# Gram products of a convolution stage: four pairs of buffers in a tile of their own

### What does this kernel compute?

```python
x = x + _L0_conv_ref(_ln_c(x), ...)

def _L0_conv_ref(x0, w11, g1, b1, m1, v1, w12, g2, b2, m2, v2, wfc, bfc):
    x = jnp.einsum('bchw,oc->bohw', x0, w11)
    x = jax.nn.relu(_bn(x, g1, b1, m1, v1))
    l1 = jnp.sum(jnp.abs(x), axis=1, keepdims=True)
    x = x / jnp.maximum(l1, L1_EPS)
    iu0, iu1 = np.triu_indices(C, k=1)
    gram = x[:, iu0] * x[:, iu1]
    y = jnp.einsum('bphw,op->bohw', gram, w12)
    y = jax.nn.relu(_bn(y, g2, b2, m2, v2))
    cat = jnp.concatenate((y, x0), axis=1)
    return jnp.einsum('bchw,oc->bohw', cat, wfc) + bfc[None, :, None, None]
```

### What was edited?

The gram buffers get a tile of their own with four pairs of 384 columns, where two pairs lay inside `h1`. Buffer numbers go by k modulo 4, and VectorE waits for the contraction of k - 4 where it waited for that of k - 2. The lists of steps of all engines are as they were.

```diff
+GRAMS = 4
...
         h1 = sb("h1", [128, 4, PIX])
-        gram = h1[:, :, 0:BANK]
+        gram = sb("gram", [128, 2 * GRAMS, BANK])
...
-                    mm = pe.matmul(PS[64 * half:64 * half + 64, Y_BANK[c % 2], 0:BANK], w, gram[:, 2 * (t % 2) + half, :],
+                    mm = pe.matmul(PS[64 * half:64 * half + 64, Y_BANK[c % 2], 0:BANK], w, gram[:, 2 * ((GT * c + t) % GRAMS) + half, :],
                                    start=t == 0, stop=t == GT - 1, skip_group_check=True)
...
-                if n >= 4:
-                    ve.wait_ge(y_mm, n // 2 - 1)
-                ve.tensor_tensor(gram[:, 2 * (t % 2) + half, :], src, amp[:, c, half, :],
+                if k >= GRAMS:
+                    ve.wait_ge(y_mm, k - GRAMS + 1)
+                ve.tensor_tensor(gram[:, 2 * (k % GRAMS) + half, :], src, amp[:, c, half, :],
                                  ALU.mult).then_inc(gram_done, 1)
```

### What did one profiled run look like?

One profiled execution on the slowest core, in us unless ns is written; L12 is line 12 of the kernel. 1 busy time (PEld: TensorE's weight loads), 2 busy tenths in 40 slices (PEclk: granted clock), 3 DMA queues, 4 the chain that ended last, 5 costly groups with the idle time before them and its releaser, 6 DMA issues.

```text
span 283.3 us, 6439 instructions
## 1 busy us (share of the span) xinstructions
PE 266.0 (94%) x2468; PEld 134.3 (47%) x2468; DVE 161.0 (57%) x369; ACT 140.8 (50%) x215; POOL 33.9 (12%) x75
## 2 busy tenths in 40 slices
PE   6899999999988899999999999998999999999993
PEld 6454434336655455666356434323344444444672
DVE  3576896788844485575752448494344444444444
ACT  2460424533535747027622455454556666666671
POOL 6205464600014400000000000000000000000000
PEclk9999999999999999999999999999999999999999
DMA  7807777761000000000005991000957800700010
GB/s 185 302 2 198 198 229 191 234 225 80 0 2 0 3 0 0 2 2 2 0 14 140 223 211 24 2 0 13 204 131 167 169 0 2 187 0 3 0 41 21
DMA packets 11694, 24.16 MB, mean 85 GB/s; under 512 B 2608, under 2 KB 4528, under 8 KB 11536
## 3 DMA queue, kind: packets, MB, share of 16 engines
q1 hardware_dynamic: 9936, 19.26, 26.6%
q0 software_dynamic: 1328, 3.84, 5.4%
q10 hardware_dynamic: 400, 0.66, 0.9%
HBM read 14.79 MB, written 1.33 MB: 57 GB/s over the span
## 4 chain that ended last, share of the span: by engine, by line
PE 74%; DVE 13%; ACT 5%; issue 4%; DMA 2%; DVEq 1%; SPq 0%; ACTq 0%
PE PS L814 20%; PE PS L792 20%; PE PS L756 6%; PE PS L521 5%; PE PS L623 5%; PE PS L575 3%; PE PS L555 3%; PE PS L729 2%; PE PS L612 2%; DMA early<-early_in 2%; PE PS L706 2%; DVE h L1120 2%; PE PS L588 2%; ACT Q L855 1%; DVE D L1301 1%
## 5 line engine op out<-in xcount | busy, mean ns | idle before, releaser
L792 PE MATMUL PS<-N,late 64*64 64x512 f32 (+1 forms) x640 | 71.6, 550 | 0.7 <-ACT amp L935 0.5
L935 ACT ACTIVATE h<-PS,late 128x1024 f32<-128x1024 f32 (+1 forms) x40 | 39.3, 1025 | 29.3 <-PE PS L792 29.3
L935 ACT ACTIVATE amp<-PS,late 128x1024 f32<-128x1024 f32 (+1 forms) x40 | 39.2, 1026 | 29.0 <-PE PS L792 28.9
L792 PEld LDWEIGHTS PS<-N,late 64*64 64x64 f32 x640 | 26.6, 132 | 35.1 <-issue 33.7
L814 PE MATMUL PS<-h,late 64*64 64x512 f32 (+1 forms) x320 | 35.2, 549 | 0.9 <-DVE D L1301 0.9
L814 PE MATMUL PS<-amp,late 64*64 64x512 f32 (+1 forms) x320 | 35.5, 549 | 0.0
L1301 DVE SCALAR_TENSOR_TENSOR D<-PS,late,moved 128x512 f32<-128x512 f32 (+1 forms) x24 | 14.8, 657 | 30.9 <-PE PS L814 23.1
L1301 DVE SCALAR_TENSOR_TENSOR D<-PS,late,gB_odd 128x512 f32<-128x512 f32 x16 | 11.3, 746 | 27.2 <-PE PS L814 27.2
L1307 DVE TENSOR_TENSOR X<-D,X 128x512 f32<-128x512 f32 (+1 forms) x40 | 25.3, 634 | 2.1
L408 POOL DMA_DIRECT2D moved<-amp x40 | 19.8, 499 | 24.5 <-DMA moved<-amp 11.9
L814 PEld LDWEIGHTS PS<-h,late 64*64 64x64 f32 x320 | 13.9, 133 | 17.6 <-issue 14.6
(11 more groups left out here) (152 smaller groups left out, 281.7 us busy)
## 6 DMA issues: line engine op xcount, KB each, us to landing
gB_odd<-gates_hbm SPq DMA_DIRECT2D x4, 1024.0 KB, 13.1
moved<-amp SPq DMA_DIRECT2D x40, 96.0 KB, 3.2
moved<-amp POOLq DMA_DIRECT2D x35, 96.0 KB, 2.9
moved<-gates_hbm SPq DMA_DIRECT2D x4, 512.0 KB, 7.5
moved<-gates_hbm SPq DMA_DIRECT2D x2, 1024.0 KB, 9.1
late<-late_in SPq DMA_DIRECT2D x1, 1860.0 KB, 7.2
moved<-gates_hbm SPq DMA_DIRECT2D x4, 256.0 KB, 5.0
mix<-mix_in SPq DMA_DIRECT2D x1, 949.5 KB, 9.2
```

The source lines that it names most:

```text
L792: mm = pe.matmul(PS[64 * r:64 * r + 64, 2 * ring(n) + half, 0:w], L("w1")[rows, u:u + 64], N[rows, a:a + w], start=True, stop=True, skip_g ...
L935: act.activation(h2[n // 2 % 2][:, 2 * (n % 2):2 * (n % 2) + 2, 0:w], pair(ring(n), w), ACT.Gelu, bias=L("b1")[:, BLOCKS * g + b:BLOCKS * ...
```

### How long did it take before?

| | |
|---|---|
| median of 3 runs | 283.84 us (283.62 to 285.29) |
| the profiled execution's own time | 285.2 us |
| its span in the profile | 283.3 us |
| TensorE busy (matmul) | 266.0 us, 94% of the span |
| VectorE busy | 161.0 us, 57% |
| ScalarE busy | 140.8 us, 50% |
| gram multiplies on VectorE, line 1120, shifts by DMA | 40, 546 ns each |
| gram contractions on TensorE, line 623 | 96 matmuls, 507 ns each, overlapping |

### What was expected?

TensorE was taken to set the pace between 30 and 66 us. Its idle gaps of 0.34, 0.29, 0.46 and 0.24 us make 1.33; 1.1 of that off 283.84 gives 282.7 us, between 281.6 and 283.9 us.

### What happened to the run time?

Change in run time: -0.58%.

The kernel with four pairs took 282.33 us (median of 11 runs, 281.9 to 285.03) against 284.77 us for the kernel before in the same comparison (11 runs). The ratio is 0.9942, with a 95% interval of 0.9914 to 0.9969; that is 0.58% of 284.77, or 1.65 us, with an interval from 0.88 to 2.45 us. The ratio is one of averages. The two medians lie 2.44 us apart, because the times of the kernel before fall into two groups, five from 283.62 to 283.88 us and six from 284.77 to 285.46 us, and the median is the lowest of the upper group. The profiled execution took 282.96 us, with a span of 281.1 us; TensorE was busy for 263.8 us, VectorE for 160.3 us. A gram multiply takes 544 ns and a contraction 505 ns (546 and 507 ns before).

What follows compares the result with a forecast made beforehand.

Steps and rivals of the forecast that it cites:

- Bound by TensorE: Between 30 and 66 us TensorE sets the pace; of VectorE's 2.9 us of waits only TensorE's idle time, 1.33 us, counts.
- The first wait: VectorE's 0.65 us wait for line 623 goes, and with it TensorE's 0.34 us idle for the norm rows behind it.
- The gap of 0.29 us: TensorE's idle time for gram products while VectorE is busy throughout; goes because VectorE enters that stretch 0.65 us earlier.
- The later waits: TensorE's idle gaps of 0.46 and 0.24 us for gram products go, the last perhaps only in part.
- The root chain: It borders on the last TensorE gap and must follow its own TensorE work, so that gap may stay in part.
- VectorE's wait of 1.19 us: This wait for line 623 goes but buys nothing, since TensorE works on without a gap behind it.
- The transfers: Transfers into the slots can only begin earlier; the second mixture's use of its buffer keeps its waits.
- The strongest way to the other side: Gaps only move to the amplitude and norm chain through ScalarE, new tile places cost tenths: 284.1 us; no chance given.

### Why the prediction came out near, and which of its terms were wrong

**The main cause.** The kernel got faster because VectorE may write gram buffers further ahead of the contractions on TensorE, so that TensorE, which sets the pace of this stage, finds its products ready. With the new tile and still two pairs the kernel took 283.48 us against 283.64 us for the kernel before (ratio 0.9989, 0.9961 to 1.0016), and VectorE's four waits for contractions were there as before. With four pairs the whole change measured a ratio of 0.9942 (0.9914 to 0.9969), 1.65 us. With three more matmuls whose results nobody reads at TensorE's start in both kernels (the longer start), four pairs took 282.01 us and the two pairs of before 283.37 us, 1.36 us apart. In their traces the stretch from the norm sums of chunk 1 (line 597) to the first expert matmul (line 706) fell from 58.90 to 57.45 us, by 1.45 us. The 1.65 us of the whole change has an interval from 0.88 to 2.45 us, so it does not contradict these two.

**Bound by TensorE, VectorE's waits worth little in themselves.** The prediction said that of 2.9 us of VectorE's waits only what TensorE then stood idle for would count. That held. The four waits, 0.65, 0.30, 1.19 and 0.76 us, all went, and with some shorter ones that no row marks they brought 1.45 us.

**The first wait.** The prediction took 0.34 us for the norm rows (line 640) and 0.29 us for the contractions behind them, because VectorE would enter its busiest stretch 0.65 us earlier. This step failed: it entered that stretch 0.09 us earlier. The timelines of VectorE, first two pairs and then four, both with the longer start, in which the line-597 matmuls begin at 23.29 and at 22.80 us:

```profile
29.07 1.19 DVE L1120 TENSOR_TENSOR h<-moved,amp 128x384 f32<-128x384 f32 x2 [0.65 <-PE PS L623]
30.17 0.25 DVE L1104 TENSOR_TENSOR rl1rows<-rl1sq,rl1high 128x96 fp32r<-128x96 f32 x1
30.34 0.55 DVE L1126 TENSOR_TENSOR yraw<-PS,yraw 128x384 f32<-128x384 f32 x1
...
31.76 5.62 DVE L1120 TENSOR_TENSOR h<-moved,amp 128x384 f32<-128x384 f32 x11
```

```profile
27.86 1.07 DVE L1121 TENSOR_TENSOR gram<-moved,amp 128x384 f32<-128x384 f32 x2
28.84 0.25 DVE L1105 TENSOR_TENSOR rl1rows<-rl1sq,rl1high 128x96 fp32r<-128x96 f32 x1
29.75 0.56 DVE L1127 TENSOR_TENSOR yraw<-PS,yraw 128x384 f32<-128x384 f32 x1 [0.66 <-PE PS L641]
...
31.18 5.17 DVE L1121 TENSOR_TENSOR gram<-moved,amp 128x384 f32<-128x384 f32 x11
```

The eleven multiplies begin at 31.76 - 23.29 = 8.47 us with two pairs and at 31.18 - 22.80 = 8.38 us with four. Between the old wait and these multiplies VectorE has the scaling of `yraw` to do, which needs TensorE's spread of the norm rows. The 0.65 us that it no longer waited for a buffer it waited for that spread, 0.66 us. TensorE, having had its norm rows early, then stood idle for 0.46 us in front of a contraction. A kernel that ran ahead in chunks 0 and 1 alone kept 0.09 us over the whole stage.

**Inside the busy stretch.** The gap of 0.29 us did go, but not for the reason that the prediction gave. The eleven multiplies took 5.62 us with two pairs and 5.17 us with four, though no wait is marked in either row: with two pairs the buffers held them back between one another. Twice in it about 1.15 us lay between the starts of one pair of multiplies and the next, where 0.94 us lie between them with four. The gap stood in front of the last contraction of chunk 1. Counted from the norm sums of chunk 1, by the starts of single matmuls in the traces, that contraction began at 11.57 us with two pairs and at 11.27 us with four, and the first contraction of chunk 2 at 12.51 and 12.20 us. With the depth in chunks 0 and 1 alone they began at 11.27 and 12.42 us, so the gap moved on by one contraction and the lead fell back to 0.09 us; with the depth from chunk 2 on alone they began at 11.57 and 12.51 us. By the next norm sums TensorE was 0.31 us ahead with four pairs, 0.09 us with the depth in chunks 0 and 1 alone, and 0.01 us with the depth from chunk 2 on alone. This part needs depth on both sides of the boundary, and it is why the two halves, 0.09 and 1.14 us, do not add up to 1.45. The two terms of together 0.63 us were worth 0.31 us in the whole change: 0.09 for the earlier entry and 0.22 inside the stretch.

**The later waits.** The prediction took 0.46 and 0.24 us, and thought that the last would stay in part. Depth from chunk 2 on alone gave 1.14 us where these terms make 0.70. The two marked gaps gave about 0.4 us each: the contractions around the first began 1.34 us apart with two pairs and 0.93 us in that kernel, those around the second 1.10 and 0.70 us. The marked 0.24 us stood for more than itself, since the records of neighbouring matmuls overlap where nothing is waited for. The root chain that borders on it did not hold anything back. With four pairs and the longer start VectorE waited for ScalarE's roots at that place, and TensorE's lead stayed:

```profile
59.98 0.95 DVE L1032 RECIPROCAL roots<-roots 96x128 f32<-96x128 f32 x1 [1.21 <-ACT roots L867]
```

The rest came where no gap is marked. The prediction said that behind VectorE's wait of 1.19 us TensorE works on without a gap, and took nothing for it. The timeline of the kernel before marks none there. But eight contractions take 1.51 us when their products lie ready, and these two rows took longer:

```profile
48.65 1.63 PE L623 MATMUL PS<-h,early 128*64 128x384 f32 x8
...
55.58 1.70 PE L623 MATMUL PS<-h,early 128*64 128x384 f32 x8
```

The second row lies behind that wait. Around it the lead that depth from chunk 2 on alone gave TensorE over two pairs grew by 0.19 us, from 0.47 us at the centering in front (26.61 - 26.14) to 0.66 us at the centering behind (32.28 - 31.62). The longer time of the first row stayed with more depth: its second contraction begins 0.76 us behind the first with two pairs and with four.

**The transfers.** The prediction said that the transfers into the slots can only begin earlier. With four pairs and the longer start the traces agree for those that SyncE issues, to about 0.1 us, but not for all that GpSimd issues. The last one for the last shift of chunk 2 began 11.14 us behind the norm sums of chunk 1 in the kernel before and 11.66 us behind them in the kernel after, and VectorE wanted its data earlier (it used them at 15.37 us before, and at 14.98 us with four pairs and the longer start). So the change took slack away from this transfer, and in one profile VectorE had to wait for it, as told below.

**The sum.** The prediction took 1.1 us off 283.84 and named 282.7 us; 282.33 us were measured. It came near by luck in part, because its errors ran against each other: two terms of 0.63 us that were worth 0.31, two terms of 0.70 us with 1.14 us in their place, and 0.23 us taken off for a root chain that held nothing back. The base, 283.84 us, was a median of three runs; later ones of the same kernel were 284.77 us (11 runs) and 283.64 us (31 runs). The strongest way to the other side, in which the gaps would only move to the amplitude and norm chain through ScalarE, was right for the first wait in that the gap moved to the norm chain, though not through ScalarE, and was borne out in no other place; and no cost of the new place of the tiles showed.

**Why the two profiles of before and after alone mislead.** Their spans differ by 2.2 us. Of this, 1.76 us lay ahead of every gram wait, where TensorE's first four centering matmuls took 2.92 us in one execution and 1.56 us in the other, and began 0.31 us later in the first. In the stage, a transfer of shifted amplitudes for which VectorE waited 0.84 us in the profiled execution of the kernel after took 0.94 us of the 1.45 back. Whoever reads the two spans gets near the timed gain by chance, and for a wrong reason.

**What stays open.** Why the transfer came late was not found. GpSimd issued it 11.66 us behind the norm sums of chunk 1, no later than in the same kernel with the longer start (11.74 us), but it was under way for 4.05 us, where the same transfer took 2.2 to 3.2 us in the seven other profiles. VectorE waited for it in the one profile of the unchanged kernel after, and in none of the three with deeper buffers and a longer start, nor in the one that ran ahead in chunks 0 and 1. The times of the kernel after (six from 281.9 to 282.33 us, four from 282.96 to 283.65, one of 285.03) would fit late transfers or slow starts in some executions, but only the traces of those executions could show it. Depth leaves such a transfer less room: it landed 2.0 us before VectorE used its data in the kernel before, and 0.8 us before with four pairs and the longer start. By an estimate from these rows, 4.05 us under way would have cost the kernel before next to nothing: 11.14 + 4.05 = 15.19 us lies ahead of the 15.37 us at which VectorE used the data there. So the wait in the profile of the kernel after may be counted as a cost of the change. How often it comes was not measured.

### What carries over to other kernels?

Deeper buffers pay by the time in which the pacing engine really starts earlier, so follow the freed engine to its next wait: if that is for the pacing engine itself, the gain is given back there, as 0.65 us turned into 0.66 here. Add one buffer at a time and stop where the gain ends; a third pair brought 1.43 us of the 1.45 here, the fourth 0.02. And when the expected effect is half a per cent, compare the traces from a common step on, and not by their spans, which here held 1.76 us of another origin. Ask of every transfer, too, what it waits for and when its data are wanted: the freed engine wants them sooner.

### What did the runs show of the hardware beyond what was expected?

- TensorE's speed at the start differs between executions of kernels whose code is alike up to there. In the kernel before, the first four centering matmuls took 2.92 us, and in the kernel after 1.56 us, with the granted clock at 1.00 in the profile's column for both; in each, TensorE had done eighteen small matmuls (nine in the program) from 1.20 us on and then stood idle for about 1.25 us. A ratio of 1.9 in the duration would fit the two levels of 1.2 and 2.4 GHz, but the column does not show the lower one there. The Trainium skill, "TensorE: Matmul & The Clock Gate", in its Part 1, says that the number of slow matmuls at a kernel's start varies from run to run; the two durations would fit that, though no row here shows the clock low. Two other profiles with eighteen had the four at 1.56 us. With twenty-four small matmuls none of the four profiles showed more than 1.56 us, and none of the 12 times of the kernel before with this edit was above 284.22 us, where 12 of 31 without it were above 284.8 us. That these upper times are slow starts was seen in a trace only once, in the kernel before at 285.2 us.
- The stage repeats to 0.01 us between executions: 58.90 us in the kernel before, in its variant with the longer start, and with the new tile and two pairs. Differences of a tenth of a microsecond in a stage can be read from single profiles here, as long as no transfer comes late in them (58.39 against 57.45 us with four pairs), while whole times scatter by 2 us.
- A row of contractions without marked idle time can hold waits. Eight took 1.51 us at best and 1.80 us in the kernel before behind a gap of 0.29 us. The Trainium skill, "Trainium Kernel Development and Optimization", under "Performance Expectations", warns that the busy time of matmuls is a poor measure of how near a kernel is to its roofline, since they are pipelined; here TensorE's share was 94% of the span both before and after, and 1.45 us were still to be had in one stage.
